# Setup folded into the first attention, its biases made by three engines, and a new order on the second attention's shared bank

### What does this kernel compute?

```python
x = x + attn_a(layernorm(x), ...)   # 16 query heads, 4 key heads of 64, causal
x = x + ffn(layernorm(x), ...)      # two layers: windowed attention (8 heads, window 64), then gated feed-forward
x = x + attn_b(layernorm(x), ...)   # 16 heads of 8 features
x = x + ffn(layernorm(x), ...)      # the same weights again

# attn_a, where the setup acts
polarity_bias = pol[:, None, None] * (k_pos - q_pos) / 256 * causal
gtp = jnp.exp(-gamma * jnp.maximum(q_pos - k_pos, 0.0)) * causal
scores = q @ k.T / 8 + polarity_bias + (1.0 - gtp) * -1e9
out = softmax(scores) @ v

# attn_b: a small network on each head of Q and K, then a norm of each token
h1 = tanh(t @ w1 + b1); qp = h1 @ w2 + b2          # t: 8 features of a head
q1 = (qp[:8] + 1j * qp[8:]) @ hadamard             # the same for K
qe = real(R @ q1)                                  # R mixes neighbouring sequences by cos/sin of rot/2
qq = sum(qe ** 2); s = qq * kk                     # the same for K
out = softmax(s / s) @ V @ wo + bo
```

### What does the change do?

`setup` is gone. `attention_a` issues the loads itself, on two queues: ScalarE's brings the first four tiles of `x` and what the first projections need, SyncE's the rest. TensorE waits only for its identity and the three projection weights. The key mask is put into the distance table (a distance of 1e12 ahead of the diagonal), which drops one table and one operation, and each bias is now made of one ScalarE, one GpSimd and one VectorE operation, spread over the steps -6 to 1 of the pipeline. The rotation tables, angles and folded weights are made by VectorE between the steps from 24 on. The small TensorE products, and what VectorE reads of them, come in the first turn of `local_stack("l")`, and the sines at its end. In `attention_b` the users of bank `X` come in another order on all engines, three waits go, and the key bounds and the statistics of `x` are taken one iteration later.

```diff
-                        ("dist_a", np.maximum(q[:, None] - q[None, :], 0.0)),
-                        ("causal_a", causal)):
+                        ("dist_a", np.where(causal > 0, q[:, None] - q[None, :], BEYOND))):
...
-            setup(nc, a, consts, w)
-            attention_a(nc, w)
-        local_stack(nc, w, "l", finish=False)
+            attention_a(nc, w, a, consts)
+        local_stack(nc, w, "l", finish=False, prepare=True)
...
-def setup(nc, a, consts, w):
...
-                    i = h % 2
-                    k1 = st.did(nc.vector.tensor_tensor(u[:, i], e[:, i], causal[:], ALU.mult))
-                    k2 = st.did(nc.vector.tensor_scalar(v[:, i], signed[:], pol[:, h:h + 1], 8.0, ALU.mult, ALU.mult))
-                    st.wait(k1)
-                    k3 = st.did(nc.vector.tensor_scalar(u[:, i], u[:, i], -1.0, 1.0, ALU.mult, ALU.add))
-                    st.wait(k3)
-                    nc.vector.scalar_tensor_tensor(out=w.bias_a[:, :, h, :], in0=u[:, i], scalar=8.0 * NEG, in1=v[:, i],
-                                                   op0=ALU.mult, op1=ALU.add).then_inc(s["done"], 1)
...
+def prepared_weights(a, consts, w, mask_l, qs, b2):
+
...
+
+
+def placed_weights(a, w, w1):
+
...
+    return loads
+
...
 
     for _ in range(n):
-        pe.matmul(bank[:], w.ident[:], w.wqkv_l[:, 0, 0:512], start=True, stop=True)
+        pe.matmul(bank[:], w.ident[:], w.wqkv_l[:, 0, 0:512] if moving is None else moving, start=True, stop=True)
 
...
+def attention_a(nc, w, a, consts):
...
+        LOWS = 4
         FIRST, LAST = -PER_SEQ + 2, STEPS + 9
 
+        signed, dist = sb("signed", [P, TPB, T]), sb("dist", [P, TPB, T])
+        pol, gam = sb("pol", [P, HQ]), sb("gam", [P, HQ])
+        low = sb("low", [P, LOWS, TPB, T])
...
         slot_head = lambda j, e: 8 * (j // BLK) + 4 * e + j % BLK
+        head_at = lambda n: slot_head(n // 2, n % 2)
+        biases_after = lambda i: (0, 2, 3, 4, 7, 9, 12, 14, 16)[max(0, min(i - FIRST + 1, 8))]
+
+        def biases(i):
+
+            return range(biases_after(i - 1), biases_after(i))
 
...
+            @block.sync
+            def _(sp):
+                sp.dma_start(dist[:], consts["dist_a"]).then_inc(s["tables"], 16)
+                sp.dma_start(gam[:], a["L0_attn_a_gtp_gamma"].rearrange("(o h) -> o h", o=1).broadcast_to((P, HQ)))\
+                    .then_inc(s["tables"], 16)
+                sp.dma_start(pol[:], a["L0_attn_a_polarity_direction"].rearrange("(o h) -> o h", o=1).broadcast_to((P, HQ)))\
+                    .then_inc(s["tables"], 16)
+                sp.dma_start(signed[:], consts["signed_a"]).then_inc(s["tables"], 16)
+                sp.dma_start(w.wqkv_a[:, QW + KW:], a["L0_attn_a_Wv"]).then_inc(s["wkv"], 16)
+                for b in range(SLOTS // BLK):
+                    for e in range(2):
+                        sp.dma_start(w.wo_a[64 * e:64 * e + 64, BLK * b:BLK * (b + 1), :], wo_rows[b, e]).then_inc(s["wo_in"], 16)
+                sp.dma_start(w.x[:, 2 * TPB:, :], w.x_tiles[:, 2 * TPB:, :]).then_inc(s["x_rest"], 16)
+                for dst, src in loads:
+                    sp.dma_start(dst, src).then_inc(s["loaded"], 16)
+                sp.wait_ge(s["zeroed"], 4)
+                for dst, src in placed:
+                    sp.dma_start(dst, src).then_inc(s["placed"], 16)
+                sp.wait_ge(s["placed"], 16 * len(placed))
+                sp.wait_ge(s["loaded"], 16 * len(loads))
+
             @block.tensor
...
                     for j in range(SLOTS):
                         ins = pe.matmul(ps[:, OUT, 0:D], oT[:, j, :], w.wo_a[:, j, :],
...
+                pe.wait_ge(s["ident"], 16)
+                pe.wait_ge(s["wkv"], 2 * 16)
+                pe.wait_ge(s["wq"], 16)
+                keep_clock(pe, w, ps[:, SC, :], 2, w.wqkv_a[:, 0:512])
...
                     project_values(sequence_at(i, 2))
...
 
             @block.scalar
             def _(act):
+                act.dma_start(w.x[:, 0:2 * TPB, :], w.x_tiles[:, 0:2 * TPB, :]).then_inc(s["x_first"], 16)
+                act.dma_start(w.ident[:], consts["identity"]).then_inc(s["ident"], 16)
...
                 nc.scalar.preload_act_table_set("natural_log_exp_and_others")
+
+                def decays(i):
+
+                    for n in biases(i):
+                        if n == 0:
+                            act.wait_ge(s["slopes"], 1)
+                        if n >= LOWS:
+                            act.wait_ge(s["bias"], n - LOWS + 1)
+                        h = head_at(n)
+                        nc.scalar.activation(low[:, n % LOWS], dist[:], ACT.Exp, scale=gam[:, h:h + 1]).then_inc(s["decay"], 1)
 
...
 
...
                 for i in range(FIRST, LAST):
+                    if i > FIRST:
+                        decays(i)
...
                             dve.wait_ge(s["exps"], 4 * (i - 1))
+                        if i < PER_TILE:
...
+                def slopes():
+
...
+                    st.wait(n)
...
+                def bias(i):
+
+                    for n in biases(i):
+                        dve.wait_ge(s["below"], n + 1)
+                        h = head_at(n)
+                        nc.vector.scalar_tensor_tensor(out=w.bias_a[:, :, h, :], in0=signed[:], scalar=pol[:, h:h + 1],
+                                                       in1=low[:, n % LOWS], op0=ALU.mult, op1=ALU.add).then_inc(s["bias"], 1)
...
+                def rotation_table(n):
+
+                    if not 0 <= n < DEPTH * 2 * TPB:
...
+                    if n == 0:
+                        dve.wait_ge(s["loaded"], 16 * len(loads))
...
+                    cos = w.rot_l[:, l, c, t, 0, :]
...
+                def placed_tables(n):
+
+                    if n == 0:
+                        dve.wait_ge(s["placed"], 16 * len(placed))
+                        st.did(nc.vector.tensor_copy(w.had8[:], w.had[:].unsqueeze(1).broadcast_to((2 * NQ, NQ, 2 * NQ))))
...
+                        l = n - 5
+                        st.did(nc.vector.tensor_scalar(w.b2_l[:, l, :], w.b2_l[:, l, :], b2[:, l:l + 1], None, ALU.mult))
+
+                dve.wait_ge(s["x_first"], 16)
                 variances(0)
+                slopes()
...
                 normalise(0)
-                variances(1)
...
                         variances(sequence_at(i, 15))
                     normalise(sequence_at(i, 7))
+                    bias(i)
+                    if i >= 24 and i % 2 == 0:
...
+                nc.gpsimd.memset(w.eps_t[:], EPS).then_inc(s["pool"], 1)
+                nc.gpsimd.memset(w1[:], 0.0).then_inc(s["zeroed"], 1)
+                nc.gpsimd.memset(w.had[:], 0.0).then_inc(s["zeroed"], 1)
+                nc.gpsimd.memset(w.w2_b[:], 0.0).then_inc(s["zeroed"], 1)
...
+                nc.gpsimd.memset(w.b2_l[:], 1.0).then_inc(s["ones"], 1)
...
+                def below(i):
+
+                    for n in biases(i):
+                        pool.wait_ge(s["decay"], n + 1)
+                        nc.gpsimd.tensor_scalar(low[:, n % LOWS], low[:, n % LOWS], -1.0, -8.0 * NEG, ALU.add, ALU.mult)\
+                            .then_inc(s["below"], 1)
+
...
                     add_queries(queries_at(i, 4))
...
+                def small_products():
+
+                    pe.matmul(ps[:, FF, 0:2 * NQ], w.w2T[:], w.had[:], start=True, stop=True)
+                    pe.matmul(ps[:, FF, 2 * NQ:2 * NQ + 1], w.had8[:].rearrange("p r n -> p (r n)"), w.b2col[:], start=True, stop=True)
+                    for l in range(DEPTH):
+                        for part in range(2):
+                            for c, k in enumerate(CHUNKS):
+                                lo, at = HID * part + P * c, SHIFTS + (2 * l + part) * HIDT + c
...
+                    ins.then_inc(s["small_ps"], 1)
+
...
+                    elif prepare:
+                        pe.wait_ge(s["small"], 1)
...
                         keep_clock(pe, w, ps[:, FF, :], 1)
+                    if t == 0 and prepare:
...
+                if prepare:
+                    nc.scalar.activation(w.mix_b[:, 0:NQ // 2, :, :], w.angr[:], ACT.Sin).then_inc(s["trig"], 1)
+                    nc.scalar.preload_act_table_set("natural_log_exp_and_others")
...
+                def small_tables():
+
+                    dve.wait_ge(s["small_ps"], 1)
+                    for i in range(2):
+                        st.did(nc.vector.tensor_copy(w.w2_b[:, i, 2 * NQ * i:2 * NQ * (i + 1)], ps[:, FF, 0:2 * NQ]))
+                    st.did(nc.vector.tensor_copy(w.b2_b[:], ps[:, FF, 2 * NQ:2 * NQ + 1]))
...
 
...
                     rotate(job(t, 1), 0)
+                    if t == 0 and prepare:
...
                         pe.wait_ge(s["low"], 2 * g + 1)
-                        if g >= 1:
-                            pe.wait_ge(s["squared"], 2 * g - 1)
                     pe.matmul(ps[:, X, :], w.wkq_b[:, kind, :], xT[:], start=True, stop=True).then_inc(s["proj"], 1)
...
                     pe.wait_ge(s["mix"], g + 1)
```

(129 more changed lines are left out.)

230 lines of the change are left out of this document (55 added, 175 removed).

### What did one profiled run look like?

One profiled execution on the slowest core, in us unless ns is written; L12 is line 12 of the kernel. 1 busy time (PEld: TensorE's weight loads), 2 busy tenths in 40 slices (PEclk: granted clock), 3 DMA queues, 4 the chain that ended last, 5 costly groups with the idle time before them and its releaser, 6 DMA issues. The chain is left out here.

```text
span 2386.5 us, 51570 instructions
## 1 busy us (share of the span) xinstructions
PE 2222.8 (93%) x18436; PEld 1312.7 (55%) x18436; DVE 1818.9 (76%) x4343; ACT 1528.9 (64%) x3710; POOL 1321.1 (55%) x1112
## 2 busy tenths in 40 slices
PE   1999999999979999999999889998899999999997
PEld 1566666666546556565655533333456556565564
DVE  7677777777678888888888635545788888888884
ACT  2566766766646766766666557773576776766664
POOL 0566666666556666667776500001666667667673
PEclk9999999999999999999999999999999999999999
DMA  4000000000000000000000000000000000000000
GB/s 147 1 2 1 1 2 1 2 1 1 1 1 1 2 1 2 2 2 2 2 2 2 1 1 1 1 1 1 1 2 2 1 2 1 2 6 6 10 6 14
DMA packets 14128, 14.17 MB, mean 6 GB/s; under 512 B 3194, under 2 KB 11572, under 8 KB 13876
## 3 DMA queue, kind: packets, MB, share of 16 engines
q1 hardware_dynamic: 13876, 10.87, 1.5%
HBM read 8.77 MB, written 2.10 MB: 5 GB/s over the span
## 5 line engine op out<-in xcount | busy, mean ns | idle before, releaser
L681 ACT ACTIVATE a_ex<-a_sc,a_neg_max 128x256 f32<-128x256 f32 x512 | 256.1, 503 | 130.0 <-DVE a_neg_max L765 129.9
L852 POOL TENSOR_TENSOR a_pr<-a_ex,a_inv 128x512 f32<-128x512 f32 x256 | 260.9, 1040 | 88.5 <-DVE a_inv L776 88.4
L1617 POOL TENSOR_TENSOR l_pr<-l_pr,l_inv 128x512 f32<-128x512 f32 x128 | 132.3, 1039 | 146.2 <-DVE l_inv L1453 146.0
L1617 POOL TENSOR_TENSOR m_pr<-m_pr,m_inv 128x512 f32<-128x512 f32 x128 | 132.3, 1039 | 139.1 <-DVE m_inv L1453 139.1
L835 POOL TENSOR_TENSOR a_qk<-a_r 128x512 f32<-128x512 f32 x80 | 102.0, 1275 | 192.3 <-DVE a_r L742 192.3
L765 DVE CUSTOM_DVE_ANT_0 a_sc<-a_ps,bias_a 128x256 f32<-128x256 f32 x512 | 193.2, 415 | 0.0
L1585 POOL TENSOR_TENSOR m_qk<-m_r 128x1024 f32<-128x1024 f32 x64 | 150.8, 2356 | 49.1 <-PE m_ps L985 28.3
L1585 POOL TENSOR_TENSOR l_qk<-l_r 128x1024 f32<-128x1024 f32 x64 | 150.8, 2356 | 48.0 <-PE l_ps L985 28.6
L1890 ACT ACTIVATE b_hidden<-b_ps,b_b 128x1024 f32<-128x1024 f32 x128 | 141.0, 1111 | 40.6 <-PE b_ps L1761 39.8
L1290 ACT ACTIVATE m_pr<-m_ps,m_neg_max 128x128 f32<-128x128 f32 x512 | 144.0, 377 | 8.4 <-DVE m_neg_max L1444 8.0
L1290 ACT ACTIVATE l_pr<-l_ps,l_neg_max 128x128 f32<-128x128 f32 x512 | 144.1, 377 | 8.4 <-DVE l_neg_max L1444 8.0
(11 more groups left out here) (280 smaller groups left out, 5930.5 us busy)
## 6 DMA issues: line engine op xcount, KB each, us to landing
out<-x SPq DMA_DIRECT2D x8, 256.0 KB, 2.3
wqkv_l<-in_L_ffn_wqkv SPq DMA_DIRECT2D x1, 1536.0 KB, 8.6
w_l<-in_L_ffn_w SPq DMA_DIRECT2D x1, 682.0 KB, 9.9
wqkv_a<-in_L_attn_a_Wq SPq DMA_DIRECT2D x1, 512.0 KB, 4.0
wo_l<-in_L_ffn_wo SPq DMA_DIRECT2D x1, 512.0 KB, 9.8
wo_a<-in_L_attn_a_Wo SPq DMA_DIRECT2D x4, 128.0 KB, 3.0
setup_signed<-const_signed_a SPq DMA_DIRECT2D x1, 256.0 KB, 2.9
setup_dist<-const_dist_a SPq DMA_DIRECT2D x1, 256.0 KB, 3.0
```

The lines of the kernel that those rows point to most:

```text
L681: nc.scalar.activation(ex[:, i % 2, k, e, :], sc[:, i % 2, k, e, :], ACT.Exp, bias=neg_max[:, i % 2, k, e:e + 1], scale=-1.0, accum_out=to ...
L852: nc.gpsimd.tensor_tensor(pr[:, u % 4], ex[:, i % 2, k], inv[:, i % 2, k, :].unsqueeze(2).broadcast_to((P, 2, T)), ALU.mult).then_inc(s["p ...
L1617: nc.gpsimd.tensor_tensor(pr[:, n % 2, e], pr[:, n % 2, e], inv[:, n % 2, e, :].unsqueeze(2).broadcast_to((P, 4, P)), ALU.mult).then_inc(s ...
```

### What were the times without the change?

| | |
|---|---|
| time, median of 3 | 2388.55 us (2387.34 to 2390.82) |
| the profiled execution, time / span | 2388.52 us / 2386.5 us |
| TensorE matmuls busy | 2222.8 us (93%) |
| VectorE busy | 1818.9 us (76%) |
| ScalarE busy | 1528.9 us (64%) |
| GpSimd busy | 1321.1 us (55%) |
| DMA | 14.17 MB, nearly all in the first of 40 slices, 147 GB/s there |

### What was expected?

The prediction put all 56.8 us of setup on the path, as the pipeline behind keeps TensorE busy nearly without a gap. Terms: 43 + 1 + 6 - 5 - 5 - 1 - 1 = 38 us less, so 2350 us, range 2338 to 2363.

### Faster or slower?

The kernel now needs 1.6% less time.

The changed kernel takes 2349.1 us (median of 4, 2345.45 to 2352.38) where the kernel before took 2387.95 us beside it: a ratio of 0.984, 95% interval 0.9828 to 0.9852, or 38.9 us less. The profiled execution took 2348.74 us with a span of 2346.9 us, before 2388.52 and 2386.5.

The account below looks back on a forecast made before the run.

Parts of the forecast that it names:

- The setup leaves the path: Kernel start: TensorE's first matmul, at 56.76 us, would come at about 14 us once first tiles and weights land; 43 us gained.
- One leading keep-clock matmul less: Kernel start: one of three leading keep-clock matmuls goes, at about 0.9 us, counted as 1 us gained.
- The longer ramp: First attention's ramp: sixteen biases of 0.69 us fit VectorE's idle time but wait on ScalarE and GpSimd; 5 us lost.
- The tables between the steps: First attention: the rotation tables, some 35 short VectorE operations made between pipeline steps, would cost 1 us.
- go where VectorE has slack: First attention: the claim that VectorE's slack takes the rotation tables' some 35 short operations for 1 us.
- Small products and the sine's table: Stage after the first attention: small products cost 4.7 us again, counted as 5; the sine's table load costs 1 us.
- The second attention: Second attention: new order puts heavy pairs between neighbours that make TensorE wait 5.6 and 4.9 us; 6 us gained.
- counting two waits for all: Second attention: the 6 us gain rested on TensorE's waits for the squares, 5.6 us, and for the residual, 4.9 us.
- statistics leave the residual: Second attention: the new order takes statistics out of the residual; no size of its own within the 6 us gain.
- The strongest way to slower: Ramp biases cost 16 x 3 us, shared bank adds 1 us to each of eight groups: 2408 us; slower 0.02.

### Why the prediction held, and which of its terms did not

The time was forecast at 2350 us and measured at 2349.1 us. Two causes make up the gain, about half each: TensorE's first matmul comes 46.4 us earlier, of which some 19 us are left when the second attention begins, and that attention is 19.4 us shorter. Of the large terms only the start was sized about right. The others missed in both directions and the misses cancelled; that the total came out this close was luck.

- **The setup leaves the path (forecast 43 us, measured 46.4).** TensorE's first matmul moves from 56.76 to 10.39 us. It waits for the query weights, which land at 10.4 us and not at the 14 forecast. The transfers were sized well: the estimate took 10 us for 2.2 MB at 220 GB/s, and in the first 10.4 us the changed kernel moved 218 GB/s, which is 2.3 MB. What did not come was the 4 us added for the first issue and for sharing; the first transfer is issued at 0.73 us. Net of what the first attention and the stage behind it give back, about 19 us of the 46.4 are left.

- **One leading keep-clock matmul less (forecast 1 us, measured 1.7).** The profile has two records for each of these matmuls, and the forecast read one record as one matmul. Three took 5.46 us before, two take 3.75 us. This gain is already inside the 13.4 us of the next point.

- **The longer ramp (forecast 5 us, measured 13.4).** The mechanism was named and its size missed. The prediction fitted sixteen VectorE operations of 0.69 us into idle time. Five in a row took 4.91 us (0.98 us each), in step with GpSimd's five (4.36 us). TensorE idled 3.48 us meanwhile for ScalarE's copy of the turned queries: the copy stood behind exponentials, and these waited for VectorE to free one of four buffers. So a late bias held up all three engines in their order. With twelve of the sixteen biases left out, the distance from the first matmul to the first output projection fell from 63.5 to 52.2 us (50.1 before) and the kernel took 2337.67 us; its gain on the kernel before is 9.8 us larger than the change's, and it ran beside the same loads. The granted clock of 0.50 in 40 to 50 us was a small part. With it held at 1.00 by 17 further keep-clock matmuls the time was 2351.5 us, like the change's: a query projection took 1.13 us and not 2.08, but the added matmuls delayed it by 2.1 us.

- **The tables between the steps (forecast 1 us, measured 9.3).** The step "go where VectorE has slack" failed. From the first to the last output projection the changed kernel needs 553.8 us, before 544.5; with the tables made in one piece behind the loop, 544.3. VectorE was 80% busy, but its idle time was no reserve for work put into its order. Before, TensorE was busy without a gap from 129 to 429 us. Now it waits 3.3 us in five places for keys that ScalarE copies late, 2.5 us in two places for a rotation by VectorE (1.27 us of it at 163.08 us) and 0.7 us for normalised `x`. ScalarE is late since it waits for VectorE in its turn, as 4.44 us ahead of the exponential at 171.85 us. These waits come to 6.5 us; where the other 3 arise is not shown. The operations were also longer than priced. A product of 128x64 took a median of 0.49 us between the steps and 0.22 behind the loop, a cast of 128x512 0.97 and 0.42 us. Where three of them were looked at, each ended with a GpSimd operation that ran beside it. How much of the 9.3 us is their length and how much their place in the order is not shown. In one piece behind the loop, with nothing hidden, they cost 5.8 us (7.8 us from the last projection's start to the next stage's first matmul at 624.77, less the 2 us it takes in the changed kernel), which is less than the 9.3 us in "slack". That kernel took 2345.82 us; by its time alone it can't be told from the change. The Trainium skill, GPSIMD Engine Reference, section Specifications, says that GpSimd's SBUF interfaces are shared with VectorE, with contention for instructions of two SBUF inputs or in a 2-port mode. The trace agrees for the products, which read two SBUF tensors (a 128x32 one took 1.26 us beside a GpSimd operation of 1.28 us); the shift, which reads one of its inputs from PSUM, kept its 0.41 us. For the cast, which has one input, no trace shows in which mode it ran.

- **Small products and the sine's table (forecast 5 and 1 us, measured 4.8 for the two).** The lead falls from 23.5 us at the first projection of the next stage to 18.7 us at its first turned probabilities. That the sum fits the forecast is partly luck. The small products were priced at the 4.72 us that 24 of their records took in the setup; here the same 24 took 2.55 us, and with the four others TensorE was held for 2.9 us. Behind them the granted clock read 0.56 from 660.7 to 664 us, and four projection records took 3.38 us where they had taken 1.88, 1.5 us more. By the end of that stage it is 18.5 us, so the sine and its two table loads cost nothing: they ran on ScalarE from 1362.98 us, when TensorE still had work until 1369.1 us.

- **The second attention (forecast 6 us, measured 19.4).** This is the other half of the result, and the largest miss: the step that failed is counting two waits for all. The changed stage put into the kernel before, and nothing else, gave 2366.74 us against 2386.31. The prediction read two waits of TensorE, 5.6 and 4.9 us, and halved them. But the same list held six further ones. All eight come to 21.6 us, of which the change left 3.9; the difference, 17.7 us, is close to the gain. The forecast also said in passing that statistics leave the residual, and gave it no price. It had a large one: with the key bounds and the statistics put back, the changed kernel took 2362.99 us, some 15 us of the gain lost. Moving these two alone gave only 9.7 us (8.2 between the same two matmuls of the traces), the rest of the order alone about 4 (4.8), both together 19.6 (19.4). Each removes a stop of TensorE of its own. With the bounds and statistics moved, the waits for the squares (5.6 us) and for the split keys (3.4 us) remained; with only the order moved, the wait for the residual (5.1 us) remained and one for the value products (2.6 us), now asked for earlier, was new. A group took 29.0 us before, 28.1 with the bounds and statistics moved, 28.2 with the rest of the order and 26.7 with both. So the halves take off 0.9 and 0.8 us and both 2.3. Of the 0.6 us between, 0.4 is the length of that new wait, which only the kernel without the moves has; the rest is not shown. The last output matmul comes 3.2 to 3.4 us sooner behind the last hidden one wherever bounds and statistics are moved.

- **The strongest way to slower** was a chain of biases of about 3 us each. Where they came in a row they cost about 1 us each, since the three engines worked on different biases at the same time.

### What carries over to other kernels?

Price work moved into a saturated pipeline by the stop it puts into an in-order engine, not by that engine's idle share: 9.3 us in slots of a VectorE that was 80% busy, against 5.8 us in one exposed piece. Look also at which other engine queues behind the one that is held: ScalarE's copies came late because its exponentials waited for VectorE. When users of a shared buffer are reordered, add up all waits of the bottleneck engine in that stage and look for what stands, on the engine that frees the buffer, between its last read and the work it does afterwards; moving only one side gave 9.7 or 4 us where both gave 19.6. A total that comes out right says little: here the costs of the ramp and of the tables were each put 8 us too low, against a gain put 13 us too low in the second attention and 3 us at the start.

### What did the runs show of the hardware that was not expected?

- VectorE's and GpSimd's SBUF work held each other up. In the ramp, five GpSimd operations in a row beside five biases of VectorE took 0.87 us each, where one alone took 0.62. A VectorE product of 128x32 took 1.26 us beside a GpSimd addition of 1.28 us, where two such products took 0.29 us with GpSimd idle; a cast of 128x512 took 0.97 us beside one and 0.42 us with GpSimd idle. That the GpSimd operation is what holds it is read from the ends, which match within 0.3 us, and not isolated by a run of its own.
- TensorE's granted clock fell to 0.50 (1.2 GHz) behind idle time of 3.48 us at 33.7 to 37.2 us, and read 0.50 until 50 us. With further keep-clock matmuls in that idle time it read 1.00 (2.4 GHz) throughout the ramp. The Trainium skill, TensorE: Matmul & The Clock Gate, Part 1, says that the default state is throttled and activity releases the throttle; the two ramps agree. Holding the clock brought no time: what it gave, about 1 us, was less than the added matmuls cost.
- The granted clock fell behind a stretch of small matmuls. TensorE ran nothing but 28 records of 1 to 16 columns from 657.8 to 660.7 us, and the granted clock read 0.56 in the 3.3 us behind them, where it had read 1.00 at the same place before the change.
- The granted clock of a window can read 1.00 where matmuls are slow. The first four keep-clock records, at 10.39 us, took 3.75 us, and four at 29.96 us took 1.88 us; both windows of 5 us read 1.00. In the same way the 24 records of the small products took 2.55 us in the next stage and 4.72 us in the setup, where little had run on TensorE before them and the granted clock reads 1.00 too.
